# Two gather loops of a graph kernel: equal batches in layer 1, finds placed earlier and singly, and five of sixteen quads from the table in layer 0

**Profile.** How to read it: one execution, slowest core, us unless ns; L and a number is a source line. 1 busy time by engine, 2 the same in 40 slices (tenths; PEclk the granted TensorE clock), 3 DMA queues, 4 the chain that set the end, 5 groups by cost and what they waited for, 6 DMA issues and landing times. The chain is left out here.

```text
span 6103.4 us, 111708 instructions
## 1 busy us (share of the span) xinstructions
PE 4315.3 (71%) x17539; PEld 3041.8 (50%) x17540; DVE 4118.4 (67%) x10700; ACT 2559.3 (42%) x7595; POOL 3184.0 (52%) x3083
## 2 busy tenths in 40 slices
PE   0345115888888888858977888888888888349991
PEld 0233113555555555556855566666666666236660
DVE  7999985777777777753457676777777776643338
ACT  6655332222222222233434565556655665513331
POOL 3433445777777777652213666666666666252220
PEclk9755557999999999958988888888888888659995
DMA  4000002333333333334555334333333344543436
GB/s 98 7 17 18 1 0 88 108 107 107 108 108 106 106 106 106 93 116 102 115 132 162 102 103 102 103 102 105 103 103 103 102 101 102 186 136 93 93 93 180
DMA packets 378387, 598.17 MB, mean 98 GB/s; under 512 B 81092, under 2 KB 279928, under 8 KB 377944
## 3 DMA queue, kind: packets, MB, share of 16 engines
q0 software_dynamic: 140304, 386.07, 22.1%
q1 hardware_dynamic: 221016, 189.64, 13.1%
q10 hardware_dynamic: 16976, 21.50, 1.0%
HBM read 502.49 MB, written 97.36 MB: 98 GB/s over the span
## 5 line engine op out<-in xcount | busy, mean ns | idle before, releaser
L2263 POOL DMA_INDIRECT X<-table,g_place x1248 | 1219.8, 977 | 724.6 <-PE ps L2457 435.7
L1002 POOL DMA_INDIRECT b_rows<-table,b_place x1248 | 1204.1, 965 | 419.1 <-issue 339.1
L1132 PE MATMUL ps<-b_rows,b_spot 128*128 128x256 f32 x3328 | 966.9, 403 | 222.0 <-DVE X L1037 214.8
L2457 PE MATMUL ps<-X 128*128 128x258 f32 x3328 | 1030.1, 447 | 130.6 <-DVE X L2311 59.4
L2397 ACT ACTIVATE X<-X,g_e 128x129 f32<-128x129 f32 x3328 | 1015.7, 390 | 1.8
L1037 DVE TENSOR_TENSOR X<-X,ps 128x256 f32 x1664 | 701.0, 421 | 461.0 <-PE ps L1132 269.0
L2338 DVE TENSOR_TENSOR acc<-acc,ps 128x258 f32 x1664 | 703.0, 422 | 392.2 <-PE ps L2457 335.1
L1132 PEld LDWEIGHTS ps<-b_rows,b_spot 128*128 128x128 f32 x3328 | 538.1, 188 | 633.9 <-issue 600.1
L2457 PEld LDWEIGHTS ps<-X 128*128 128x128 f32 x3328 | 670.6, 219 | 359.7 <-issue 242.2
L1820 PE MATMUL ps<-m_W,e_hT 128*128 x2616 | 766.9, 423 | 7.3 <-DVE e_z L1759 6.0
L1084 ACT ACTIVATE b_rows<-ps,first_w 128x256 f32<-128x256 f32 x416 | 163.3, 475 | 1173.4 <-PE ps L1113 1173.4
(11 more groups left out here) (299 smaller groups left out, 5212.1 us busy)
## 6 DMA issues: line engine op xcount, KB each, us to landing
e_xb<-dram_sent SPq DMA_DIRECT2D x218, 129.0 KB, 2.1
g_src_rows<-sorted_src SPq DMA_DIRECT2D x208, 128.0 KB, 3.0
c_yr<-dram_back SPq DMA_DIRECT2D x98, 256.0 KB, 3.0
b_rows<-table,b_place POOLq DMA_INDIRECT x1248
X<-table,g_place POOLq DMA_INDIRECT x1248
m_W<-in_L_ffn_w_dram ACTq DMA_DIRECT2D x2, 8192.0 KB, 42.4
e_last_b<-in_L_ffn_b_dram SPq DMA_DIRECT2D x114, 128.0 KB, 4.7
e_last_b<-in_L_ffn_expert_b_dram SPq DMA_DIRECT2D x104, 128.0 KB, 3.9
```

What stands on the lines that cost most here:

```text
L1002: nc.gpsimd.indirect_dma_start(rows[:, far_n[j], k, :], None, dram["table0"][:, :], bass.IndirectOffsetOnAxis(place[:, j, k:k + 1], 0)).th ...
L1132: nc.tensor.matmul(sum_ps[k], spot[:, n, k, :], rows[:, n, k, :], start=True, stop=True).then_inc(summed, 1)
L2263: nc.gpsimd.indirect_dma_start(rows[:, q, k, :], None, dram["table1"][:, :], bass.IndirectOffsetOnAxis(place[:, q, k:k + 1], 0)).then_inc( ...
L2457: nc.tensor.matmul(bank[k % MAINS][:, 0:2 * HW], spot[:, q, k, :], rows[:, q, k, 0:2 * HW], start=True, stop=True).then_inc(summed, 1)
```

**Timings so far.**

| what | value |
|---|---|
| three executions, median (lowest to highest) | 6,102.75 us (6,101.0 to 6,103.42) |
| the profiled execution, its time / its span | 6,105.12 us / 6,103.4 us |
| busy share of the span: TensorE / VectorE / ScalarE / GpSimd | 71% / 67% / 42% / 52% |
| 1,400 to 1,800 us (layer 0 gather): TensorE / VectorE / GpSimd busy, granted clock | 331.65 / 281.80 / 303.74 of 400 us, 1.00 |
| 4,100 to 4,500 us (layer 1 gather): TensorE / VectorE / GpSimd busy, granted clock | 340.85 / 281.97 / 253.97 of 400 us, 0.87 |

**Reference program.**

```python
# x: 6250 x 256 f32; src, dst: 206,250 edges; both layers use the same edges
edge_index = jnp.stack([src, dst])
x = x + L0_gnn(_layernorm(x), edge_index, edge_weight, W)   # the layer 0 gather
x = x + L0_ffn(_layernorm(x)[None], ...)[0]
x = x + L1_gnn(_layernorm(x), edge_index, W, b, a, 6250)    # the layer 1 gather
x = x + L1_ffn(_layernorm(x)[None], ...)[0]

# inside L0_gnn
x_proj = jnp.einsum('nd,od->no', x, W)
out = segment_sum(edge_weight[:, None] * x_proj[src], dst, 6250)   # edge_index[0] is called dst here

# inside L1_gnn, for each of two heads
h = x @ Wh.T + bh
score = (h @ ah[:D])[src] + (h @ ah[D:])[dst]
e = exp(-where(score > 0, score, 0.2 * score))
h_prime = segment_sum(e[:, None] * h[dst], src, n) / segment_sum(e, src, n)[:, None]
```

**Change tried.** Layer 0: a round is now sixteen quads, five of them from the table: four with sources in two neighbouring tiles, and one whose sources may span three (three products a column instead of two). So 520 of 1,664 columns come from the table and 1,144 are loaded (1,248 before). Row buffers are still eight, and are used in turn. The finds of a near quad are placed one by one between the sums of the three quads ahead, and VectorE builds one-hot columns and adds sums in alternation instead of four and four. The code behind the sort picks and numbers the two kinds of near column, and row numbers in the table are 16 bits wide instead of 8.

Layer 1: each batch of eight now has two near and six loaded columns; the near columns are still 416. Their two finds are placed two batches ahead, behind the sums of columns 1 and 3 of each batch, one copy out of PSUM serves both, and the compares that make their one-hot matrices come four columns at a time, one in each batch. The small operations that rate a batch are spread over three places of the batch before. The tile numbers of a batch are read in two parts, of two and of six.

```diff
-NEAR = SLOTC // 4
-KIND = [("near", 0), ("far", 0), ("far", 1), ("far", 2), ("near", 1), ("far", 3), ("far", 4), ("far", 5)]
-SPOTS, FARS = 8, 6
-ROUNDS = SLOTC // (QUAD * SPOTS)
-assert ROUNDS * QUAD * SPOTS == SLOTC and NEAR == ROUNDS * 2 * QUAD
-assert 3 * (SLOTC + 1 - NEAR) + NEAR - 1 > SLOTC + NT * (NT - 1)
+POSITIONS, SLOTS = 16, 8
+NEARS, FARS = (0, 3, 6, 9, 12), (1, 2, 4, 5, 7, 8, 10, 11, 13, 14, 15)
+TWOS = 4
+ROUNDS = SLOTC // (QUAD * POSITIONS)
+NEAR2, NEAR3 = ROUNDS * TWOS * QUAD, ROUNDS * (len(NEARS) - TWOS) * QUAD
+NEAR = NEAR2 + NEAR3
+assert ROUNDS * QUAD * POSITIONS == SLOTC and sorted(NEARS + FARS) == list(range(POSITIONS))
+assert 3 * (SLOTC + 1 - NEAR2) + NEAR2 - 1 > SLOTC + NT * (NT - 1)
+assert 4 * (SLOTC + 1 - NEAR) + NEAR - 1 > SLOTC + NT * (NT - 1)
...
-                near = c["near"][0:1, :].rearrange("p (n t) -> p n t", t=2)
-                link(nc.vector.tensor_scalar(near[:, :, 0], final[0:1, 0:NEAR], TILE_OF_DST, 63,
+                link(nc.vector.tensor_scalar(c["near"][0:1, :], final[0:1, 0:NEAR], TILE_OF_DST, 63,
                                              ALU.logical_shift_right, ALU.bitwise_and))
-                link(nc.vector.tensor_scalar(near[:, :, 1], near[:, :, 0], 1, None, ALU.add))
...
+        LIGHT_LEAD, TAKE_LEAD = 5, 4
+        FIND_AFTER = {(3, 1): 0, (3, 3): 1, (2, 1): 2, (1, 1): 3}
+        COPY_AFTER = {3: (0, 1), 2: (2,), 1: (3,)}
...
+        def far_column(i, j):
+            return NEAR + (i * NF + j) * QUAD
+
+        def near_column(i, d):
+            return (i * TWOS + d) * QUAD if d < TWOS else NEAR2 + (i * (ND - TWOS) + d - TWOS) * QUAD
+
         def column(i, n):
-            if KIND[n][0] == "near":
-                return (i * 2 + KIND[n][1]) * QUAD
-            return NEAR + (i * FARS + KIND[n][1]) * QUAD
-
-        far_n = [n for n in range(SPOTS) if KIND[n][0] == "far"]
-        near_n = [n for n in range(SPOTS) if KIND[n][0] == "near"]
+            return near_column(i, NEARS.index(n)) if n in NEARS else far_column(i, FARS.index(n))
+
+        def tiles_of_near(d):
+            return 2 if d < TWOS else 3
+
...
             @block.gpsimd
             def _(pool):
                 def body(i, first, last):
-                    for j in range(FARS):
-                        pool.wait_ge(placed, i * FARS + (j + 1))
-                        if not first:
-                            pool.wait_ge(summed, i * (SPOTS * QUAD) + (far_n[j] + 1 - SPOTS) * QUAD)
+                    for j, n in enumerate(FARS):
+                        pool.wait_ge(placed, i * NF + (j + 1))
+                        slot_free(pool, i, n, first)
                         pool.sem_inc(turn, 1)
                         for k in range(QUAD):
                             nc.gpsimd.indirect_dma_start(
-                                rows[:, far_n[j], k, :], None, dram["table0"][:, :],
+                                rows[:, n % SLOTS, k, :], None, dram["table0"][:, :],
                                 bass.IndirectOffsetOnAxis(place[:, j, k:k + 1], 0)).then_inc(rows_in[j], 16)
                 rounds_of(pool, body)
 
             @block.vector
             def _(dve):
-                def build(i, j, first):
-                    if not first:
-                        dve.wait_ge(summed, i * (SPOTS * QUAD) + (far_n[j] + 1 - SPOTS) * QUAD)
+                def build(i, j, k):
+                    g = far_column(i, j) + k
+                    nc.vector.tensor_scalar(spot[:, FARS[j] % SLOTS, k, :], iota[:, :], c["src"][:, bass.ds(g, 1)],
+                                            c["w"][:, bass.ds(g, 1)], ALU.is_equal, ALU.mult).then_inc(far_spot, 1)
+
+                def light(i, d, first):
+                    dve.wait_ge(near_in[d], i * 16 + 16)
+                    hot_free(dve, i, d, first)
+                    dve.sem_inc(turn, 1)
+                    for t in range(tiles_of_near(d)):
+                        last = nc.vector.tensor_scalar(hot[:, d % HOTS, t, :, :].rearrange("p k n -> p (k n)"),
+                                                       near_rows[:, d, :], pidx[:, t:t + 1], None, ALU.is_equal)
+                    last.then_inc(hot_ready, 1)
+
+                def add(i, n, k, tile, very_first):
+                    dve.wait_ge(summed, (i * POSITIONS + n) * QUAD + (k + 1))
+                    if not very_first or k > 0:
+                        dve.wait_ge(added, (i * POSITIONS + n) * QUAD + k)
+                    dve.sem_inc(turn, 1)
+                    at = X[:, bass.ds(tile, 1), :].rearrange("p a d -> p (a d)")
+                    nc.vector.tensor_tensor(at, at, sum_ps[k], ALU.add).then_inc(added, 1)
+
+                def step(i, n, first, last, back):
+
+                    if back:
+                        tiles = numbers(nc, mybir.EngineType.DVE, tid, column(*back), QUAD, NT)
+                    if n in FARS:
+                        slot_free(dve, i, n, first)
                         dve.sem_inc(turn, 1)
                     for k in range(QUAD):
-                        g = column(i, far_n[j]) + k
-                        nc.vector.tensor_scalar(spot[:, far_n[j], k, :], iota[:, :], c["src"][:, bass.ds(g, 1)],
-                                                c["w"][:, bass.ds(g, 1)], ALU.is_equal, ALU.mult
-                                                ).then_inc(far_spot, 1)
-
...
-                light(0, 0, True)
+                        if n in FARS:
+                            build(i, FARS.index(n), k)
+                        if back:
+                            add(*back, k, tiles[k], first and n == LAG)
+                        if k == 1:
+                            for d, ahead in led_by(n, LIGHT_LEAD):
+                                if not ahead:
+                                    light(i, d, first)
+                                elif not last:
+                                    light(i + 1, d, False)
+
+                for d, at in enumerate(NEARS):
+                    if at < LIGHT_LEAD:
+                        light(0, d, True)
 
                 def body(i, first, last):
-                    for n in range(SPOTS):
-                        kind, at = KIND[n]
-                        if kind == "far":
-                            build(i, at, first)
-                        elif at == 0:
-                            light(i, 1, first)
-                        elif not last:
-                            light(i + 1, 0, False)
+                    for n in range(POSITIONS):
                         if n >= LAG:
-                            add(i, n - LAG, first and n == LAG)
-                        elif not first:
-                            add(i - 1, n - LAG + SPOTS)
+                            step(i, n, first, last, (i, n - LAG))
+                        else:
+                            step(i, n, first, last, None if first else (i - 1, n - LAG + POSITIONS))
...
                 rounds_of(dve, body)
 
...
+                def find(i, d, k, first):
+                    if k == 0:
+                        tiles[d] = numbers(nc, mybir.EngineType.PE, near, near_column(i, d), QUAD, NT - 1)
+                        pe.wait_ge(hot_ready, i * ND + (d + 1))
                     if not first or d > 0:
...
+                        if n in FARS:
+                            pe.wait_ge(far_spot, (i * NF + j) * QUAD + (k + 1))
                         if not first or n >= 1:
-                            pe.wait_ge(added, (i * SPOTS + n - 1) * QUAD + (k + 1))
+                            pe.wait_ge(added, (i * POSITIONS + n - 1) * QUAD + (k + 1))
                         pe.sem_inc(turn, 1)
-                        nc.tensor.matmul(sum_ps[k], spot[:, n, k, :], rows[:, n, k, :],
+                        nc.tensor.matmul(sum_ps[k], spot[:, n % SLOTS, k, :], rows[:, n % SLOTS, k, :],
                                          start=True, stop=True).then_inc(summed, 1)
-
...
-        TURN_AT, LIGHT_AT, RATE_AT = 1, 3, 5
-        FIND_AFTER, COPY_AFTER = (0, 2, 5, 7, 10, 12, 15, 17), (6, 11, 16, 20)
-        assert ROUNDS * OCT * RING == SLOTC and NEAR == ROUNDS * OCT
+        NEAR_OF, FAR_OF = 2, OCT - 2
+        HALF = RING // 2 * NEAR_OF
+        AHEAD = 2
+        TURN_AT, RATE_AT, LIGHT_AT = 1, 2, 5
+        FIND_AFTER, COPY_AFTER = (1, 3), 1
+        rounds = SLOTC // (OCT * RING)
+        assert rounds * OCT * RING == SLOTC and NEAR2 == rounds * RING * NEAR_OF
...
-        def column(i, q):
-            return i * OCT if q == 0 else NEAR + (i * FAR_OCTS + (q - 1)) * OCT
+        def near_at(i, q):
+            return i * (RING * NEAR_OF) + q * NEAR_OF
+
+        def far_at(i, q):
+            return NEAR2 + (i * (RING * FAR_OF) + q * FAR_OF)
+
+        def column(i, q, k):
+            return near_at(i, q) + k if k < NEAR_OF else far_at(i, q) + (k - NEAR_OF)
+
+        def tiles_of(engine, row, i, q):
+            return (numbers(nc, engine, row, near_at(i, q), NEAR_OF, NT)
```

(160 more changed lines are left out.)

324 lines of the change are left out of this document (151 added, 173 removed).

**Predicted.** It took GpSimd's loads to bound layer 0, and in layer 1 not GpSimd but VectorE's need of about 33 us a round. 6,103 - 118 (layer 0) - 182 (layer 1) + 4 (sort) = 5,807 us, range 5,740 to 5,895.

**Effect.** Faster: a run takes 5.4% less time than it did.

The changed kernel takes 5,772.69 us (median of four executions, 5,766.46 to 5,776.24) against 6,103.09 us of the kernel before (median of four as well): a ratio of 0.9458, 95% interval 0.9447 to 0.9470, 330.4 us less. The profiled execution has a span of 5,774.1 us.

What follows compares the result with a forecast made beforehand.

Steps and rivals of the forecast that it cites:

- Layer 0 is paced by GpSimd's loads: Layer 0 gather loop: GpSimd's indirect loads set the pace at 1.277 us each, waiting little for TensorE (35.2 of 1,200 us).
- 104 loads less give 133 us: Layer 0 gather loop: taking away 104 of 1,248 loads at 1.277 us each saves 133 us.
- the additional products take 15 back: Layer 0, TensorE: 312 more table products, about 145 us, mostly fit into idle time; 15 us lost, leaving 118 us gain.
- Layer 1 falls from 37.5 to 34 us a round: Layer 1 gather loop: GpSimd's floor 30.6 us a round, VectorE needs about 33, 34 expected; 3.5 x 52 = 182 us gain.
- VectorE's compares hold TensorE up in the batch without finds: Layer 1, old round: large compares in the batch without loads hold TensorE up; its clock falls to 0.57 for some 8 us.
- equal batches keep it at 1.00: Layer 1, changed round: equal batches should keep TensorE's clock at 1.00 throughout, part of the 182 us gain.
- The small operations behind the sort cost 4 us: Behind the sort: the few small VectorE operations add 4 us.
- The way to a slower kernel: Both loops: finds delay sums, split register loads lengthen VectorE's batches, clock sinks oftener; about 6,190 us; chance of slower 0.04.

**Why the prediction was right, and where its terms were off.**

The prediction was 5,807 us with a range of 5,740 to 5,895; 5,772.7 us were measured, 330 us less than before where 296 were forecast. It named the right two loops, the loads as layer 0's pace, and equal batches with a full clock as layer 1's gain. What it took for the reason of the low clock did not hold, and its term for layer 0 came out exactly by luck. The main cause of the measured gain is the even layer 1 round: put alone into the old kernel, clear of a stall that its placement brings, it gives 216.5 us of the 330.

**Layer 0 is paced by GpSimd's loads, at 1.277 us each.** Right for the loads' own pace: with 1,248 loads and the new order in a body of eight quads the loop took 1,582.2 us, 1.268 us a load, and no load waited over 0.3 us. With 1,144 loads and a body of sixteen quads it took 1,485.0 us, 1.298 us a load; there, from a third of the loop on, TensorE's sums hold the loads back about once a round.

**104 loads less give 133 us, and the additional products take 15 back, 118 us in all.** The sum was 118.3 us, but not for those reasons. The new order of builds, adds and finds gave 21.1 us with the number of loads unchanged, a gain that the forecast had not booked; most of it came behind the last load, where the last add followed after 6.7 us instead of 20.6. The fifth quad in its longer body gave 97.2 us. Missing are 35 of the 132 us that 104 loads are worth, and they stand between the loads: 16 gaps longer than 0.6 us, 32 us more than the usual 0.3 us each. Of them 14 begin 7 to 9 us after the start of a stall that the forecast had not seen. With a body of sixteen quads VectorE stands still for about 4 us once a round (83.8 us in 1,200 us) behind its loop's branch, and the instruction queue carries 186 packets instead of 64. TensorE then waits 3.3 us for the adds, its clock falls (0.62 in the 4 us behind), and a free row buffer comes late for the loads. With a body of eight quads there is no such stall. The two errors, 21 and 20 us, cancelled, which is luck, and the loop itself differed by 7 us between three executions of the same layer 0 code (1,477.8 to 1,485.0 us). What the additional products cost by themselves stays open: TensorE is 90% busy in this loop, so they may take part in the lag, and no long body without a stall was found, since moving the loop by 187 instructions left the stall in place.

**Layer 1 falls from 37.5 to 34 us a round, 182 us.** The right direction, and too small: 209.5 us, from 37.2 to 33.2 us a round (1,936.6 and 1,727.1 us by 52). VectorE had been thought to need 33 us a round, and 1 us was added for losses. That 33.2 came out does not show VectorE as the floor: it is busy 76% of the time.

**The clock: VectorE's compares hold TensorE up in the batch without finds and let it fall; equal batches keep it at 1.00.** The last part is right: it is 1.00 in every window of this loop that was read (in layer 0, of which the forecast said nothing, it went from 1.00 to 0.97). The compares are not the reason: with the two large ones parted in the old loop the clock stayed at 0.87 and the time at 6,102.2 us. TensorE's missing work is at least part of it: six unused products a round in the batch without finds raised the clock from 0.87 to 0.93 and gave 49 us although TensorE had more to do. The compares are a second cause that counts only behind the first: parting them with the clock raised gave another 34 us, and putting the changed kernel's compares together into one batch cost 64 us at a clock of 0.98, of which the lower clock may have made up to half. So TensorE at its low clock sets the pace of the old loop, and behind it stands VectorE's clump. The two mended in the old loop bring 82 us, after paying for the unused products. The rest of the 209.5 us, some 127, comes with what these runs did not part: the clock at 1.00 instead of 0.93, all batches with the same six loads and two finds, and the rating spread over three places. How it divides between those stays open.

**What limits layer 1 now** is no full engine: TensorE is busy 71%, VectorE 76%, and among the longest waits are TensorE's for ScalarE's scaling (265 us in 1,200) and ScalarE's for VectorE's rating (399 us). The ring of these hand-overs was not taken apart.

**The small operations behind the sort cost 4 us.** The first add came 3.3 us later. Right.

**The way to a slower kernel** that was named, finds that hold back the sums and split register loads, did not happen. One that was not named could have: the changed layer 1 loop in the old kernel took 6,215.8 us, slower than no change at all, until 16 idle instructions in front moved it.

**What to carry to other kernels.**

Where an engine's work in a loop comes in a lump, look at the granted clock in windows shorter than the round. Here TensorE spent some 10 us of each round of 37 at half clock, and mending VectorE's lump alone paid nothing, while it paid 34 us with the clock raised. Price a change in a loop by the engine that issues back to back (here 0.97 + 0.30 us an indirect load), and then look whether its gaps grow: what the others lose counts only once they hold it up, as they did here from a third of the loop on. A wait that the profile calls "issue" can be one for another engine; compare its longest with the usual one. And after any change of a loop read the row of the instruction queue: if its packets grow with the number of passes and an engine shows a wait of several us for issue once a pass, shift or shorten the loop before judging the change. Here shifting by 16 instructions helped one loop and shifting by 187 did not help the other.

**What the runs showed of the hardware that was not expected.**

A loop can stall at its own branch while instructions are fetched. The same VectorE loop of 263 instructions took 2,055.6 us for 52 rounds when it lay at 2,812 to 3,074 of the compiled program, and 1,726.1 us at 2,828 to 3,090: 6.6 us in each of its 50 looped passes, and (309 - 64) / 50 = 4.9 instruction packets a pass. Behind its branch the next instruction came after 3.9 to 5.0 us in the first place and after 0.3 us in the second. The loop of 424 instructions had (186 - 64) / 24 = 5.1 packets a pass and stood still 2.8 to 3.7 us behind its branch in both places where it was put; one of 216 instructions had none of it.

Such a stall can cost more than its own engine's time. In layer 0 of the changed kernel TensorE was idle for 3.27 us behind it, and in the window from 1,852 to 1,856 us, when it worked again, its clock was 0.62.

The Trainium skill, "Runtime: NRT & Kernel Launch", section "Instruction fetch mechanics", says that most engines hold 512 instructions (TensorE 2,048), refilled in blocks of 256, and that "a taken branch whose target isn't in the current 2-page window forces a DMA fetch of the target page before execution can continue". The loop of 263 instructions agrees: it stalls where it touches three such blocks and not where it touches two. The loop of 424 touches two by the same count in both of its places and stalls in both (186 and 187 packets), which the section does not explain; here the measurement decides, and why is open.
